# Token factors' transfers behind a pair's weight load, the quotient's product on VectorE, and weight parts reordered

## The edit

`spread_factors` is split into the put and the spread. In pair 5 SyncE issues the load of pair 7 before it waits for the factors; the spread follows in pair 6, behind the load of pair 8. The quotient's product goes from GpSimd to VectorE, in `over`. In the first `ffn`, `centre` is in slot 10, weight sums are in other slots, and two steps at the end come before the last hidden tile. `weight_sums` is split; in Run(2) the high and low parts of one unit per pair come after the first four joins.

```diff
-                num=8, inv=8, quot=8, over=9, resid=9, sum_mean=10, mean=(11, 1), centre=11, square=11,
+                num=8, inv=8, over=9, resid=9, sum_mean=10, mean=(11, 1), centre=10, square=11,
-SUMS_AT = {3: (0,), 5: (1,), 9: (2,), 10: (3, 4), 11: (5,), 13: (6,)}
+SUMS_AT = {3: (0,), 5: (1,), 9: (2,), 10: (3,), 11: (4,), 12: (5,), 13: (6,)}
+BETWEEN = {0: (), 1: (), 2: (9,), 3: (11,), 4: (13,), 5: (15,)}
...
-            def spread_factors(run):
+            def put_factors(run):
...
                 sp.dma_start(factor_rows.rearrange("q (b p) -> p q b", p=P), tiny[:, 2:4, :],
                              allow_slow_non_contiguous=True).then_inc(factors_put, 16)
+
+            def spread_factors(run):
+
                 sp.wait_ge(factors_put, run.nth_rows(0, 1) * 16)
...
-                    if p == 5 and more:
-                        spread_factors(front_of(front_of(run)))
...
                     if not last or p + 2 < PAIRS:
                         load_pair(run, p + 2)
+                    if p == 5 and more:
+                        put_factors(front_of(front_of(run)))
+                    if p == 6 and more:
+                        spread_factors(front_of(front_of(run)))
...
-                if run.half:
-                    dve.wait_ge(num_done, run.nth(KT - 1, KT))
-                    dve.tensor_tensor(batch_rows(bv, run.r), batch_rows(bv, run.r), batch_rows(ea, run.r),
+                dve.wait_ge(num_done, run.nth(KT - 1, KT))
+                for b in run.batches:
+                    dve.tensor_tensor(batch_rows(bv, b), batch_rows(bv, b), batch_rows(ea, b),
                                       ALU.mult).then_inc(y0_done, 1)
...
+                    if j == SLOTS - 1:
+                        plain_lo(ahead, 0)
+                        sums_lo(ahead, 0)
                     hidden_tile(run, j)
-                    for n in unit_slot.get(j, ()):
-                        unit_lo(n)
...
                     if at(j, "centre"):
                         centre(ahead)
+                    for n in unit_slot.get(j, ()):
+                        unit_lo(n)
...
                         for n in LATE_SUMS.get(p, ()):
                             weight_sums(n)
+                            if n not in BETWEEN[p]:
+                                weight_parts(n)
...
+                    if run.is_front(2):
+                        for n in BETWEEN.get(p, ()):
+                            weight_parts(n)
                     dve.wait_ge(kept6, g * 2 + 2)
...
-                    if front and p == 2:
-                        quotient(ahead)
```

More of the change, by code:

```diff
@@ L546, in _ @@
             load_pair(Run(2), 0)
+            put_factors(Run(3))
             spread_factors(Run(3))
@@ L1380, in weight_sums, with weight_parts @@
                 dve.tensor_tensor(b[:, 2:4, 0:P], b[:, 2:4, 0:P], b[:, 2:4, P:], ALU.subtract).then_inc(wsum, 1)
+            def weight_parts(n):
                 if n < 2:
@@ L1432, in ffn @@
                         sum_blocks(ahead)
-                plain_lo(ahead, 0)
-                sums_lo(ahead, 0)
                 sums_lo(ahead, 1)
@@ L1597, in channel_sum @@
                                    ALU.add).then_inc(chan_sum, 1)
[L1599 to L1604, removed]
             def hidden_lo(run, j):
@@ L1621, in ffn @@
                 for j in range(SLOTS):
-                    if at(j, "quot"):
-                        quotient(ahead)
                     if at(j, "sum_mean"):
```

## The computation

```python
# x, ctx: (16, 256, 512) f32; W1, W3: (2048, 512); W2: (512, 2048)
k = layernorm(x)                                  # per token, over 512 channels
y = wkv(time_decay, time_first, k, ctx)           # a decayed running sum of exp(k)*v over one of exp(k), along T
x = x + tanh(g_xattn[0]) * y
n = layernorm(x)
hidden = fwht(silu(n @ W1.T) * (n @ W3.T))        # Walsh-Hadamard over 2048, normalised
x = x + tanh(g_ffn[0]) * (hidden @ W2.T)
```

## The kernel as it stood

| | |
|---|---|
| median (lowest to highest) | 1169.18 us (1168.58 to 1173.41) |
| profiled execution, its span | 1167.54 us, 1165.7 us |
| TensorE matmul busy | 1018.3 us, 87% |
| VectorE busy | 824.0 us, 71% |
| ScalarE busy, GpSimd busy | 430.5 us, 278.6 us |
| chain that ended last: PE, DVE, DMA | 55%, 12%, 9% |
| of it factor_rows<-tiny, wts<-up_stage | 5%, 4% |
| VectorE two-operand op, 128x1024 f32 in (L1334) | 1286 ns mean |
| weight load wts<-up_stage, 2 MB | 7.9 us median |
| granted TensorE clock, mean | 0.95 |

### Its profile

The page is one execution under the profiler, slowest core; times in us unless marked ns, Lnnn a source line. Parts: engine busy times, 40 slices in busy tenths (PEclk is TensorE's granted clock), DMA queues, the critical chain, the costliest instruction groups (busy, mean ns, idle before and its releaser), DMA issues.

```text
span 1165.7 us, 18219 instructions
## 1 busy us (share of the span) xinstructions
PE 1018.3 (87%) x6892; PEld 690.5 (59%) x6892; DVE 824.0 (71%) x1330; ACT 430.5 (37%) x720; POOL 278.6 (24%) x198
## 2 busy tenths in 40 slices
PE   5798987877874999689995899959995999999998
PEld 2364433555553767467773667637774666777775
DVE  7848999898882994759754796739847597564334
ACT  6765413441231442335341442424423442432221
POOL 0131332113320143212520133201441125211111
PEclk9899998998996999889997999979998999999999
DMA  9958246546605455244624446134552343334330
GB/s 357 343 226 297 101 153 223 219 174 222 237 1 198 181 181 217 63 174 181 225 101 163 145 158 228 52 166 178 182 216 87 149 182 145 145 145 181 145 145 37
DMA packets 40907, 201.73 MB, mean 173 GB/s; under 512 B 8944, under 2 KB 18288, under 8 KB 29808
## 3 DMA queue, kind: packets, MB, share of 16 engines
q1 hardware_dynamic: 40816, 200.52, 46.5%
HBM read 171.12 MB, written 29.38 MB: 172 GB/s over the span
## 4 chain that ended last, share of the span: by engine, by line
PE 55%; DVE 12%; DMA 9%; issue 5%; ACT 1%; DVEq 0%; SPq 0%; ACTq 0%
PE pl L720 7%; PE pl L721 7%; PE pl L722 7%; PE po L732 7%; PE po L734 6%; PE pg L720 5%; PE pg L722 5%; PE pg L721 5%; DMA factor_rows<-tiny 5%; DMA wts<-up_stage 4%; PE po L743 2%; PE po L741 2%; DVE work L1512 2%; DVE x L1358 1%; DVE parts L1163 1%
## 5 line engine op out<-in xcount | busy, mean ns | idle before, releaser
L1653 POOL TENSOR_TENSOR work<-work 128x512 bf16<-128x512 f32 x112 | 164.2, 1466 | 645.2 <-DVE work L1526 645.2
L732 PE MATMUL po<-work,w 128*128 128x512 f16 x456 | 173.0, 379 | 1.9 <-DVE x L1358 0.9
L734 PE MATMUL po<-work,w 128*128 128x512 f16 x456 | 172.8, 379 | 0.0
L1034 ACT ACTIVATE work<-work 128x256 f32<-128x256 f32 x168 | 68.3, 415 | 232.6 <-DVE work L1443 232.5
L720 PE MATMUL pg<-wts 128*128 128x256 f16 x448 | 124.6, 278 | 22.5 <-DVE work L1443 22.5
L720 PE MATMUL pg<-xn,wts 128*128 128x256 f16 x224 | 63.6, 284 | 77.8 <-DMA wts<-up_stage 71.6
L720 PE MATMUL pl<-xn,wts 128*128 128x256 f16 x448 | 124.4, 278 | 5.7 <-DVE work L1521 5.7
L722 PE MATMUL pg<-wts 128*128 128x256 f16 x448 | 124.8, 279 | 0.0
L721 PE MATMUL pg<-wts 128*128 128x256 bf16 x448 | 124.7, 278 | 0.0
L721 PE MATMUL pl<-xn,wts 128*128 128x256 bf16 x448 | 124.2, 277 | 0.0
L722 PE MATMUL pl<-xn,wts 128*128 128x256 f16 x448 | 123.9, 277 | 0.0
(11 more groups left out here) (197 smaller groups left out, 2204.6 us busy)
## 6 DMA issues: line engine op xcount, KB each, us to landing
wts<-up_stage SPq DMA_DIRECT2D x56, 2048.0 KB, 7.9
up_stage<-wts SPq DMA_DIRECT2D x8, 1024.0 KB, 7.4
up_stage<-wts SPq DMA_DIRECT2D x16, 512.0 KB, 3.3
ev<-ctx_t SPq DMA_DIRECT2D x7, 1024.0 KB, 10.2
xin<-x_t SPq DMA_DIRECT2D x7, 1024.0 KB, 7.1
bv<-x_tok SPq DMA_DIRECT2D x7, 1024.0 KB, 8.8
out_t<-x SPq DMA_DIRECT2D x7, 1024.0 KB, 4.4
wts<-w_t SPq DMA_DIRECT2D x11, 512.0 KB, 5.1
```

The lines of the kernel that those rows point to most:

```text
L732: pe.matmul(po[:, d, :], w2h[:, j, d * P:d * P + P], hh[:, b, :], start=start, stop=False, skip_group_check=True)
L734: pe.matmul(po[:, d, :], w2l[:, j, d * P:d * P + P], hh[:, b, :], start=False, stop=False, skip_group_check=True)
L1034: act.activation(sg[:, slot, cols], src, ACT.Silu).then_inc(acted, 1)
L1653: pool.tensor_tensor(hl[:, b, :], hf[:, slot, :], hh[:, b, :], ALU.subtract).then_inc(pair_lo, 1)
```

## On the chip

Faster: a run takes 8.4% less time than it did.

The kernel after takes 1073.49 us (median of four, 1069.69 to 1075.05); the kernel before, timed beside it, 1170.52 us (1168.58 to 1173.41). The ratio is 0.9164, 95% interval 0.9132 to 0.9197: 97.0 us less. The forecast was 1086 us, 1072 to 1104.

A forecast was written before the change was run, and what follows sets the result against it. From Run(2) on TensorE was taken to bound the kernel, except for its idle wait ahead of pair 7 in runs 2 to 6. 1169.2 - 78 (that wait) - 5 (reordering) = 1086 us, range 1072 to 1104.

The forecast's parts named there:

- Main cause: TensorE idle ahead of pair 7 in runs 2 to 6, 71.6 us; issuing that load first should make the wait vanish.
- The size of that term: Pair 7's wait: 63 us for four intervals, about 4 us left out, plus 18.9 us in Run(2); together 78 us.
- that turn: The loop's turn near 650 us, where VectorE waits for nothing the profile shows; about 4 us of 63 left for it.
- How the wait was explained: SyncE waits for VectorE's factors, then 10.92 us for the put to land, then issues pair 7's load, 9.80 us more.
- The spread behind the load of pair 8: Spread takes 5.3 us, there near the end of pair 7 when `scale` wants it; little or no new wait.
- The rival: Put, spread and load delay each other; pair 0 of five runs waits about 16 us: 1189 us; chance of slower 0.02.
- The quotient on VectorE: Its two products cost VectorE about 2 x 1.3 us in pair 3, mostly in slack.
- Weight parts and first chunk: Run(2), 22.5 us wait for joins: parts moved behind joins and first chunk's reordering may give back 5 us.
- The sum: Whole kernel: 1169.2 - 78 - 5 = 1086 us; chance 0.96 for faster by over 0.5%.

## Afterwards

### Why the prediction was right, and where it was not

**Main cause.** In five of the seven runs from Run(2) on TensorE stood waiting for pair 7's weights, 71.6 us in all, because their 2 MB load was queued behind the 4 KB transfer of the token factors into DRAM (the put), which could start only late in pair 6. Putting the load ahead of the put, and the 512 KB transfer that reads the factors back (the spread) behind the load of pair 8, and changing nothing else, took the kernel from 1171.9 to 1088.4 us, 83.5 of the 97.0 us, and left no wait for weights.

**The size of that term.** Forecast: 78 us, of which 59 in the four intervals between finishes (`finish` is the VectorE step in pair 1 of each run) and 18.9 in Run(2). Traces before and with the order alone: 539.7 - 478.8 = 60.9 and 168.0 - 147.2 = 20.8 us, together 81.7 us. Run(7), which prepares no factors, had been the right yardstick: all of it, 118.7 us, is what an interval without the wait takes, except where the loop turns. Leaving 4 us out for that turn was right too: with the order alone the interval that holds it took 122.6 us, the others 118.7. Two small slips: the mark at 400.01 us was the last of four `finish` steps and those at 937.78 and 1056.46 us the first, which made the four intervals 2 us short; and in Run(2) the wait alone, 18.9 us, was counted without the slower matmuls behind it (TensorE's busy time in that stretch fell from 127.7 to 125.3 us). A wait costs more than its idle time: in Run(3) pair 7 became 14.5 us shorter (28.86 to 14.35 us between the same step of VectorE in pairs 6 and 7), while the wait there was 12.5 us (13.2 on average over these four runs). With the put ahead of the load, where the same wait is back, the granted clock was 0.50, the lower of its two levels (1.2 GHz), at the end of it and 0.68 on average in the 8 us behind it, and the first matmuls took 0.42 instead of 0.27 us.

**How the wait was explained.** This step was only half right. I read the chain as two costs in series, SyncE's wait of 10.92 us for the put to land and the load of 9.80 us behind it, and took SyncE's waiting for the cause. With the put issued first and the load 0.5 us behind it, with no wait for landing between them, the load took 18.10 us, TensorE still waited 59.0 us in all, and the kernel took 1140.0 us. A load issued behind the put on the same queue is held up by it, whether SyncE waits or not. Dropping the wait for landing together with the other parts of the change, which are worth about 15 us, brought 32 us (1172.1 to 1140.0), so about 17 us by this estimate for the dropped wait; the other 66.5 us came only with the load ahead of the put. Why the put holds the queue stays open: its 1040 packets lie in the first 2 us of its 10.92, and for the 9 us after them no packet of the core moved.

**The spread behind the load of pair 8.** Forecast: little or no new wait. Right: the spread took 8.3 us to land (median of six) where 5.3 had been taken, and TensorE waited for no weights and no factors. The rival, that put, spread and load hold each other up for 1189 us, did not come about. With the spread put straight behind the put instead, so that the load of pair 8 was issued 11.7 us after the put instead of 5.8, the kernel took 1072.2 us, no different from 1073.5, with one wait of 1.5 us for weights. Pair 8's load has a whole pair of TensorE's work to hide in.

**The quotient on VectorE.** Forecast: about 2.6 us on VectorE a run, mostly in slack, worth nothing. It took 3.31 us there, mostly in slack: from Run(3) on TensorE's wait for the joins (the VectorE steps that combine products of block sums) is 4.0 us with it and 1.3 without. The gain on the other side was missed. GpSimd's product had stretched a VectorE step of pair 2 from 0.41 to 2.13 us, with TensorE waiting behind it, 5.7 us in the same runs. With the product back on GpSimd alone the kernel took 1077.7 us, 4.2 more by medians whose intervals overlap, and 3.1 by the marks in the traces (1.9 in Run(2), 1.2 in runs 3 to 7).

**Weight parts and first chunk.** Forecast: 5 us for all reordering. This term was mis-sized most. With the weight parts of Run(2) back in their old place alone, the kernel took 1084.6 us, 11.1 more, all inside Run(2). I saw 22.5 us of wait for the joins and guessed a fifth of it. The four moved steps, of 1.9 us of VectorE each, are 7.6 us already, and the wait for the joins in this stretch is 7.9 us longer without the move. What the guess left out is that with the shorter waits the matmuls were faster too: TensorE's busy time in the stretch was 125.3 us without the move and 120.5 with it, at a mean granted clock of 0.93 and 0.97. What the moves in the first `ffn` are worth stays open: they can't be told from the variation there (230.0 and 234.4 us for the same work).

**The sum.** Main term, moved parts and quotient make 83.5 + 11.1 + 4.2 = 98.8 us, against 97.0 us measured between before and after; nothing sizable is left over. The forecast of 1086 us was 12.5 us high, mostly for the reordering in Run(2) and the quotient, the rest for the main term.

### What to carry to other kernels

When one engine issues all transfers, look for the transfer that depends on late data and stands ahead of one whose place is already free: it should go behind. Not waiting for it may not be enough: here the load behind the 4 KB put, itself made of about a thousand pieces, still did not get through. Whether another queue would have helped was not tried. A run of the loop that lacks the suspect step (here Run(7)) is a free experiment inside the trace, and gives the size before any change is made; use the same mark in each run.

### What the runs showed of the hardware

- A 4 KB transfer in about a thousand pieces took 10.9 us to land, at a mean DMA busy share of only 0.05 in before (749.3 to 760.3 us, 1 GB/s), with no packet at all from 751 to 760 us. A 2 MB load issued 0.5 us behind such a transfer took 18.1 us instead of 8.1. A low busy share did not mean that the queue was free; nor did a high one mean that data moved, since the share was 1.07 at 35 GB/s while that load was held up.
- An f32 product on GpSimd (two instructions, 3.93 us) made a 0.41 us VectorE product of 128x256 take 2.13 us.
- Kernels whose first 230 us were the same differed there by 4.4 us from one execution to the next, more than some parts of this change are worth, so these are better read between marks of a trace than from totals.
